# Where constant buffers are set, where weights are turned, and which PSUM banks row 0's projections use

**Profiler page.** How to read it: one execution, slowest core, us unless ns; L and a number is a source line. 1 busy time by engine, 2 the same in 40 slices (tenths; PEclk the granted TensorE clock), 3 DMA queues, 4 the chain that set the end, 5 groups by cost and what they waited for, 6 DMA issues and landing times. The chain is left out here.

```text
span 1479.7 us, 32861 instructions
## 1 busy us (share of the span) xinstructions
PE 1203.0 (81%) x8239; PEld 623.9 (42%) x8240; DVE 1123.5 (76%) x3348; ACT 897.8 (61%) x2012; POOL 662.6 (45%) x772
## 2 busy tenths in 40 slices
PE   5246379994379989989989989999999988839998
PEld 4135369992012223323323323323322322229998
DVE  6898476663388898898899889889889887136665
ACT  3257335561007777777777777777777777705555
POOL 3127775554144234535635635534544521154555
PEclk7555589996559999999999999999999999958999
DMA  8022423330332233133123123223323210023332
GB/s 243 0 84 103 132 74 100 103 101 26 71 65 58 40 64 80 43 53 90 56 53 87 57 65 69 67 58 66 72 54 66 67 44 7 18 73 99 102 103 81
DMA packets 92186, 107.04 MB, mean 72 GB/s; under 512 B 12523, under 2 KB 77348, under 8 KB 92068
## 3 DMA queue, kind: packets, MB, share of 16 engines
q1 hardware_dynamic: 77984, 76.79, 22.3%
q0 software_dynamic: 10752, 26.30, 5.3%
q10 hardware_dynamic: 3332, 2.56, 0.7%
HBM read 61.74 MB, written 43.07 MB: 71 GB/s over the span
## 5 line engine op out<-in xcount | busy, mean ns | idle before, releaser
L1123 DVE TENSOR_REDUCE neg<-p_max 128x1 f32<-128x512 f32 x1024 | 679.2, 682 | 123.4 <-PE p_max L1344 122.4
L1259 ACT ACTIVATE prob<-p_s 128x512 f32<-128x512 f32 x1024 | 563.0, 599 | 239.7 <-PE p_s L1316 232.1
L1344 PE MATMUL p_max<-k_t,q_t 48*128 48x512 bf16 x1024 | 336.4, 397 | 62.0 <-DVE neg L1123 36.4
L1316 PE MATMUL p_s<-q_t,k_t 64*128 64x512 bf16 x1024 | 334.2, 385 | 28.7 <-ACT prob L1259 27.4
L1330 PE MATMUL p_o<-prob,val 128*32 128x512 f32 x2048 | 273.4, 605 | 10.5 <-ACT o_t L1265 9.5
L837 ACT ACTIVATE hid<-p_hid,pack 128x128 f32<-128x128 f32 x576 | 164.2, 368 | 171.5 <-PE p_hid L797 171.5
L1344 PEld LDWEIGHTS p_max<-k_t,q_t 48*128 48x128 bf16 x1024 | 71.8, 94 | 387.5 <-DVE neg L1123 337.5
L797 PE MATMUL p_hid<-xn_t,w_blk 128*128 128x128 f32 x1152 | 157.1, 281 | 4.6 <-DVE w_blk L752 2.5
L806 PE MATMUL p_res<-w_sb,hid 128*128 x1152 | 156.3, 279 | 1.4 <-DVE res L764 1.1
L752 DVE COPY w_blk<-w_sb 128x512 f32 x144 | 74.7, 519 | 103.2 <-PE p_hid L797 78.9
L797 PEld LDWEIGHTS p_hid<-xn_t,w_blk 128*128 128x128 f32 x1152 | 144.4, 197 | 5.6 <-DVE w_blk L752 3.2
(11 more groups left out here) (225 smaller groups left out, 1548.0 us busy)
## 6 DMA issues: line engine op xcount, KB each, us to landing
x_blk<-sorted SPq DMA_DIRECT2D x144, 128.5 KB, 2.0
q_t<-kept SPq DMA_DIRECT2D x192, 64.0 KB
kept<-parts SPq DMA_DIRECT2D x31, 384.0 KB, 2.7
k_t<-kept SPq DMA_DIRECT2D x180, 64.0 KB
xb<-x SPq DMA_DIRECT2D x16, 256.0 KB, 3.8
xr<-x SPq DMA_DIRECT2D x16, 256.0 KB, 3.2
q_t<-neg_t SPq DMA_DIRECT2D x192, 4.0 KB
sorted<-pads SPq DMA_DIRECT2D x2, 1028.0 KB, 7.1
```

Of the source, the lines that this page charges most:

```text
L1123: dve.tensor_reduce(neg[:, j, 2 * g + a:2 * g + a + 1], max_bank(n)[:], AX.X, ALU.max, negate=True)\
L1259: act.activation(prob[s % 2][:, k, :], p_s[k % 2][:], ACT.Exp, scale=SCALE)\
L1316: pe.matmul(p_s[k % 2][:], k_t[b % 3][rows, h // 2, t * P:(t + 1) * P], q_t[b % 3][rows, h // 2, :], start=True, stop=True).then_inc(s_don ...
L1344: pe.matmul(max_bank(n)[:], q_t[b % 3][rows, g, j * P:(j + 1) * P], k_t[b % 3][rows, g, :], start=True, stop=True).then_inc(max_done, 1)
```

**Timings so far.**

| what | before |
|---|---|
| time, median of 3 | 1482.3 us |
| profiled execution | 1482.0 us, span 1479.7 us |
| busy share of PE, DVE, ACT, POOL | 81%, 76%, 61%, 45% |
| first and last scatter of `route` start | 103.23, 183.87 us |
| first four scatters of `experts(0)` start | 197.89, 200.91, 205.57, 208.53 us |
| first four scatters of `experts(1)` start | 1340.89, 1342.78, 1344.67, 1346.57 us |
| 4th projection of row 0 ends (363.74 + 2.07) | 365.81 us |
| memset of pads in `attention`; next GpSimd work | 1302.37 for 1.82; 1309.90 us |

**Reference program.**

```python
x = x + attn_a(layernorm(x))      # top 128 tokens of a row by router_w; output[t] = x[l-1-t] for those, else 0
x = x + moe(layernorm(x))         # e = argmax(x @ cent.T); x + relu(ln_e(x) @ W1[e] + b1[e]) @ W2[e] + b2[e]
x = x + attn_b(layernorm(x))      # 16 heads, rotary embedding, softmax(q k / sqrt(8)) v, w_out
x = x + moe(layernorm(x))
```

**Patch.**

- `setup`: VectorE sets `val` (three), `q_t[0]` and `k_t[0]` before its first wait for x; GpSimd fills the zeros of `pads` after its constants. `pads`, `val`, `q_t[0]` and `k_t[0]` become buffers that live from the start.
- `experts(0)`: GpSimd's clearing is gone. ScalarE issues four DMA copies, of `q_t[0]` and `k_t[0]` into the others, at blocks 8, 16, 24 and 32, and its loop starts after 36 blocks written out instead of 6.
- `route`: the turning of weights and table stands behind the last chunk; the table is widened by ScalarE instead of GpSimd.
- `attention`: row 0's five projections go to `p_b`, `p_a`, `p_s[0]`, `p_s[1]`, `p_o`; VectorE's rotation reads the two of the keys from PSUM, and ScalarE no longer copies them. The second fill of pads is gone.

```diff
@@ setup, GpSimd
                         pool.sem_inc(const_ready, 1)
+                        pool.memset(pads[:, :, 0:2 * D], 0.0).then_inc(rows_set, 1)
@@ setup, VectorE
+                        for k in range(3):
+                            dve.memset(val[k][:], 0.0).then_inc(val_set, 1)
+                        dve.memset(q_t[0][:].bitcast(F32), 0.0).then_inc(rows_set, 1)
+                        dve.memset(k_t[0][:].bitcast(F32), TWO_ONES).then_inc(rows_set, 1)
+                        dve.wait_ge(val_set, 3)
+                        for k in range(3):
+                            by_head = val[k][:, 0:TPB * H * NV].rearrange("p (j h d) -> p j h d", j=TPB, d=NV)
+                            dve.memset(by_head[:, :, :, DH:DH + 1], 1.0).then_inc(val_set, 1)
@@ route, TensorE (ScalarE's part moves in the same way)
+                        chunk(0)
+                        with pe.Fori(1, CHUNKS) as r:
+                            chunk(r)
                         pe.wait_ge(w_in, 48)
...
-                        chunk(0)
-                        with pe.Fori(1, CHUNKS) as r:
-                            chunk(r)
@@ route, ScalarE, behind the chunks
+                        act.wait_ge(w_in, 48)
+                        for n in range(2):
+                            act.activation(wide[:, n].rearrange("p j (r d) -> p j r d", d=DH),
+                                           rot[:, :, n * DH:(n + 1) * DH].unsqueeze(2).broadcast_to((P, TPB, H, DH)),
+                                           ACT.Copy).then_inc(wide_ready, 1)
                         act.wait_ge(w_done, 1)
@@ route, GpSimd
-                        fill_pads(pool, pads, pad_ready)
-                        hold(pool, w_in, 48, passed)
-                        for n in range(2):
-                            pool.tensor_copy(wide[:, n].rearrange("p j (r d) -> p j r d", d=DH),
-                                             rot[:, :, n * DH:(n + 1) * DH].unsqueeze(2).broadcast_to((P, TPB, H, DH)))\
-                                .then_inc(wide_ready, 1)
-                        hold(pool, pad_ready, 3, passed)
+                        pool.iota(pads[:, :, 2 * D].bitcast(I32), [[P, pads.shape[1]]], base=T, channel_multiplier=1)\
+                            .then_inc(pad_ready, 1)
+                        hold(pool, pad_ready, 2, passed)
@@ experts, ScalarE
+                            if n == 0 and isinstance(i, int) and i in (8, 16, 24, 32):
+                                of, k = ((q_t, 1), (q_t, 2), (k_t, 1), (k_t, 2))[i // 8 - 1]
+                                act.dma_start(of[k][:], of[0][:]).then_inc(rows_out, 16)
-                        over_blocks(act, RING, relu, 0)
+                        over_blocks(act, RING if n else 6 * RING, relu, 0)
+                        if n == 0:
+                            act.wait_ge(rows_out, 64)
@@ experts, GpSimd
-                        if n == 0:
-                            clear(pool, -1)
...
-                            if n == 0 and isinstance(i, int) and i < RING:
-                                clear(pool, i)
-                        over_blocks(pool, 0 if n else RING, send_and_clear, 0)
+                        over_blocks(pool, 0, send, 0)
@@ attention, GpSimd
-                            if c == B + 1:
-                                fill_pads(pool, pads, pad_ready)
@@ attention, rotate_and_split
-                    e.wait_ge(proj_ready, PROJ * b + 2 * k + 2)
-                    o.mark(e.tensor_tensor(by_cos[k][:], raw_t[k][0][:], turn_t[0][:], ALU.mult))
-                    o.run(e.tensor_tensor(by_sin[k][:], raw_t[k][1][:], turn_t[1][:], ALU.mult))
+                    raw = raw_t[k]
+                    if b == 0 and k == 1:
+                        raw = p_s
+                        e.wait_ge(proj_done, 3)
+                    else:
+                        e.wait_ge(proj_ready, PROJ * b + 2 * k + 2)
+                    o.mark(e.tensor_tensor(by_cos[k][:], raw[0][:], turn_t[0][:], ALU.mult))
+                    if b == 0 and k == 1:
+                        e.wait_ge(proj_done, 4)
+                    o.run(e.tensor_tensor(by_sin[k][:], raw[1][:], turn_t[1][:], ALU.mult))
@@ attention, TensorE, project (ScalarE's projected reads the same banks, and not those of the keys)
-                            shared("b", (proj_ready, PROJ * b + i + 1))
+                            p_proj = p_b
+                            if b == 0:
+                                p_proj = (p_b, p_a, p_s[0], p_s[1], p_o)[i]
+                                reader["b"] = (proj_ready, PROJ)
+                            else:
+                                shared("b", (proj_ready, PROJ * b + i + 1))
```

More of the change, by code:

```diff
@@ L191, in build @@
         passed = sem("passed")
-        val_set, rows_set = sem("val_set"), sem("rows_set")
+        val_set, rows_set, rows_out = sem("val_set"), sem("rows_set"), sem("rows_out")
         def setup():
@@ L434, in make_tables @@
             return dve.tensor_copy(block_r[:], blk_s[:, 2, :])
-        def fill_pads(pool, pads, ready):
-            pool.memset(pads[:, :, 0:2 * D], 0.0).then_inc(ready, 1)
-            pool.iota(pads[:, :, 2 * D].bitcast(I32), [[P, pads.shape[1]]], base=T, channel_multiplier=1).then_inc(ready, 1)
         def send_pads(queue, part, rows, pads, pads_known, pads_out):
@@ L472, in route @@
                 tables = table_memory(0, own)
-                pads = sb("pads", [P, E + DUMP, ROW], to=own)
                 p_t = [ps(f"p_t0_{k}", [P, L], to=own) for k in range(2)]
@@ L499, in _ @@
                     def _(sp):
-                        sp.wait_ge(pad_ready, 3)
+                        sp.wait_ge(pad_ready, 2)
                         for each in sorted_rows:
@@ L572, in _ @@
                         act.dma_start(wraw[:, 3, :], w_out).then_inc(w_in, 16)
+                        chunk(0)
+                        with act.Fori(1, CHUNKS) as r:
+                            chunk(r)
+                        act.wait_ge(w_in, 48)
[3 more added lines that the diff above has]
+                                           ACT.Copy).then_inc(wide_ready, 1)
                         act.wait_ge(w_done, 1)
@@ L584, in _ @@
                             act.activation(turn_t[n][:], p_wide[n][:], ACT.Copy).then_inc(turn_ready, 1)
[L585 to L588, removed]
+                        act.wait_ge(pad_ready, 2)
                         send_pads(act, 1, rows, pads, pads_known, pads_out)
@@ L680, in _ @@
                         pool.sem_inc(passed, 1)
[L682 to L696, removed]
         def experts(n, rows, dst):
@@ L847, in send @@
                                                     res[:, k % RING, :], None).then_inc(out_sent[k % RING], 16)
-                        if n == 0:
-                            clear(pool, -1)
-                        def send_and_clear(i, k):
-                            send(i, k)
-                            if n == 0 and isinstance(i, int) and i < RING:
-                                clear(pool, i)
-                        over_blocks(pool, 0 if n else RING, send_and_clear, 0)
+                        over_blocks(pool, 0, send, 0)
                         for k in range(RING):
@@ L900, in attention @@
                 tables = table_memory(1, own)
-                pads = sb("pads1", [P, E, ROW], to=own)
                 neg = sb("neg", [P, TPB, H], to=own)
@@ L938, in attention @@
                 tables_step, pads_known = sem("tables_step"), sem("x3_pads_known")
-                pad_ready, pads_out = sem("x3_pad_ready"), sem("x3_pads_out")
+                pads_out = sem("x3_pads_out")
                 taken_set, norm_step_done, h_ready, xn_ready = sem("taken_set"), sem("norm_step_done"), sem("x3_h_ready"), sem("x3_xn_ready")
@@ L1021, in _ @@
                         over_rows(sp, -3, row)
-                        sp.wait_ge(pad_ready, 2)
                         send_pads(sp, 0, rows, pads, pads_known, pads_out)
@@ L1235, in projected @@
                         def projected(b, i):
+                            p_proj = p_b if b else (p_b, p_a, p_s[0], p_s[1], p_o)[i]
                             act.wait_ge(proj_done, PROJ * b + i + 1)
@@ L1239, in projected @@
                                 need(act, o_done, STEPS * (b - 2))
+                                if b == 0:
+                                    act.wait_ge(rot_step0, 2)
                                 act.activation(by_head(val[b % 3])[:, :, :, 0:DH],
-                                               p_b[:].rearrange("p (j h d) -> p j h d", j=TPB, d=DH), ACT.Copy)\
-                                   .then_inc(proj_ready, 1)
+                                               p_proj[:].rearrange("p (j h d) -> p j h d", j=TPB, d=DH), ACT.Copy)\
+                                   .then_inc(proj_ready, 1 if b else 3)
                                 return
@@ L1248, in projected @@
```

(25 more changed lines are left out.)

**Effect.** Run time went down by 0.77%.

The kernel after the change takes 1470.08 us, the median of 4 runs (1469.44 to 1472.39), beside 1481.58 us for the kernel before (1480.82 to 1483.75). The ratio is 0.9923, with a 95% interval of 0.9907 to 0.9939. Faster was forecast, at 1469.6 us, which is 12.7 us less than the 1482.3 us that stood for the kernel before at that time; against the 1481.58 us here the gain is 11.5.

The account below looks back on a forecast made before the run. What bounds the kernel was said to differ by stage, with the change acting at stage starts: 4.2 + 6.5 + 2.5 + 0.5 - 1 = 12.7 us, so 1482.3 becomes 1469.6 us; range 1464 to 1475.

Parts of the forecast that it names:

- 4.2 us at route's start: First route: without GpSimd's memset and copies beside VectorE's chain, the first scatter and everything behind it come 4.2 us earlier.
- 6.5 in the first expert stage: First expert stage: without GpSimd's clearing, some 60 matmuls missing over three stretches return at 9 per us, about 6.5 us.
- 2.5 at attention's start: Attention's start: spare banks start VectorE's rotation sooner, but both halves share the transfers; taken as 2.5 us gained.
- the 1 us charged for setup: Setup: VectorE's memsets, 6 to 7 us of work, stand ahead of its first statistics; charged as 1 us lost.
- the four 1 MB copies would hide behind loads issued six blocks ahead: First expert stage: the DMA copies replacing GpSimd's clearing should cost nothing, with loads six blocks ahead.
- the keys' half would start 3.7 us sooner: Attention's start: VectorE begins its rotation when the third and fourth projections end, about 3.7 us sooner.
- the queries' half gain 0.7: Attention's start: GpSimd's query half gains only 0.7 us and shares the transfers with VectorE's half.
- Pads in attention: Near attention's end: the pads' memset is followed by an idle GpSimd; removing it gains 0.5 us.
- The feared exclusion of the two engines at the start: Setup: VectorE's and GpSimd's memsets exclude one another, 4 us late; part of the slower case of about 1488.6 us, chance 0.02.

**Why the prediction was right, by errors that cancelled.**

The time lay within 0.5 us of the forecast 1469.6 us, but of its three large terms (4.2 us at route's start, 6.5 in the first expert stage, 2.5 at attention's start) only the first was sized right. The expert stage gave far less, attention's start somewhat more, the 1 us charged for setup came to 0.1, and some 2 us of luck with TensorE's clock came on top. In this document's pair of traces the gain of 11.6 us is made up of 4.1 at route's start, 1.6 in the expert stage, 3.4 at attention's start, 2.1 where TensorE's clock rose sooner, and small differences for the rest.

- **Route's start, said to gain 4.2 us: 4.1.** It was argued that VectorE's 8-element copy lasted 3.66 us because of GpSimd's memset, and that GpSimd's back-to-back scatters would pass the gain on. The first scatter came 4.01 us earlier and the last 3.98, which is 4.1 from a stage that itself began 0.1 late. With the memset put back alone, the copy took 3.66 us again, and from its start to the first scatter it took 27.87 us instead of 24.49; the memset is 3.4 of the 4.1 us, GpSimd's two copies of the rotary table, beside which VectorE's next additions took 2.92 instead of 2.19 us, the rest. The section "Who interferes with whom" of the Trainium skill's page "SBUF — State Buffer" says that VectorE's copies can run in modes that need the port pair that it shares with GpSimd, and that the one who comes second is blocked for the other's whole instruction. The trace agrees in the length of the blocking (3.66 beside 3.54 us, and 0.29 with the memset gone). It does not show the order: the copy's record begins before the memset's, at 74.63 against 74.73 us, but behind that of a GpSimd iota at 74.61.
- **The first expert stage, said to gain 6.5 us: 1.6 from its first to its last result, 2.7 by the lead at its end.** The step that failed is that the four 1 MB copies would hide behind loads issued six blocks ahead. With them the stage took 141.93 us (up to 142.30 in three more kernels that have them); with the copies left out of it, 136.28 us, that is 5.65 less; with the same bytes in 32 slices of 128 KB, 136.04 us. The clearing was undersized too: with GpSimd's clearing put back the stage took 144.85 us, 8.57 more than with neither. The estimate had counted missing matmuls over 30 us of either stage, some 60 of them. From each stage's first matmul the trace of the kernel before has 171 and 233 in 30 us, so the count was right, but the lag was not yet complete: over 40 us it is 251 and 321, 70 missing or 7.8 us at the same 9 per us. By block, the twelfth result came 29.20 us behind the first before and 21.14 in the kernel without clearing and copies, 8.1 us less. The mechanism was right: a weight-block copy of 0.43 us took 3.95 beside GpSimd's 3.53 us memset. The net effect of both, put back by one edit, was 2.9 us (144.85 - 141.93). Against the kernel before, whose stage took 143.55 us, it was 1.6; the difference lies in the last 60 blocks and was not explained. The lead over the kernel before grew by 2.7 us, from 3.98 us at the last scatter of the route to 6.70 at the stage's last result, but 1.1 of that came ahead of the first result, where TensorE's clock rose sooner.
- **How the copies cost it.** TensorE hardly waits for block loads in the kernel after, as its waits from 200 to 270 us show:

```profile
PEld p_res L795 <- issue: 5.6, 11, 1.0
PE p_res L795 <- issue: 2.5, 5, 0.8
PEld p_xn L779 <- DMA x_blk<-sorted: 0.5, 2, 0.3
```

(columns: engine, what it was about to do, what it waited for, us in total, times, longest.) Loads account for 0.5 us; the rest is idle time ahead of a block's second group of matmuls, with nothing in the profile to end it. Without the copies, and with sliced ones, the same stretch has 0.9 us of such idle time on PEld, none on PE, and no wait for loads. In the kernel's code that group begins with a register load of the block's expert. So how far ahead the loads are issued was the wrong thing to reckon with. What the burst holds up, that register load or something else, was not isolated.
- **Attention's start, said to gain 2.5 us: 3.4 between first projection and first maxima.** It was said that the keys' half would start 3.7 us sooner and the queries' half gain 0.7. Against the first projection the keys' parts left 4.4 us sooner (14.07 instead of 18.50 us) and the queries' 0.9 (14.58 instead of 15.48). With the projections back in one bank the kernel was 7.1 us slower than the whole change, and with five banks but the keys copied out first 4.4 us slower. Over the eight kernels traced, the first maxima come 33.4 to 35.7 us behind the first projection where VectorE reads the keys from PSUM (five kernels), and 37.3 to 40.4 where it does not (three). So the term is real, but single pairs of traces give anything from 1.6 to 6.9 us, because the transfers behind it took 19.7 to 24.9 us; that 2.5 us was too little is likely and not shown.
- **Pads in attention, said to gain 0.5 us: none.** GpSimd's next work behind that memset started 10.35 us earlier than before, and VectorE's reciprocal ahead of it was already 10.34 us earlier (1289.39 instead of 1299.73). The memset had filled idle time only.
- **Setup, charged 1 us: 0.1.** VectorE's memsets of `q_t[0]` and `k_t[0]` took 1.76 us each beside GpSimd's own of 3.51 us, without delaying one another, and VectorE's last one ended at 7.44 us, just before x arrived. The feared exclusion of the two engines at the start did not happen between memsets. The section "Who interferes with whom" of the Trainium skill's page "SBUF — State Buffer" says that a VectorE instruction with at most one SBUF input outside its two-port modes does not contend with GpSimd; the trace agrees (GpSimd's memset 3.51 us here, 3.54 before).
- **Not foreseen: 1.2 us behind the first maxima** (11.6 - 10.36). Most of it, 1.0 us, came at the start of the second expert stage, where TensorE's matmuls ran at the lower clock level (1.2 GHz) for less long: from the first one, at 1321.79 us, to the first group of eight in 1.06 us, at 1326.72, is 4.9 us, at a granted clock of 0.53; before, from 1332.49 to the first in 1.09 us, at 1339.41, it is 6.9 us, at 0.50. In both the engine had been idle for 15 us, and ran at 0.99 to 1.00 afterwards. Nothing in the change acts there, and over the eight kernels traced that stretch varies from 4.9 to 8.0 us: this is luck, as are the 1.1 us at the first expert stage's start (6.92 us from its first matmul to the first group at full speed before, 5.75 after).

**Main cause of the 11.5 us:** GpSimd's memsets no longer lie beside VectorE's copies in the stretches that set the end. Taking GpSimd's memset and copies away there brought 4.1 us at route's start, 3.4 of it the memset's, and 8.1 to 8.6 us in the first expert stage, of which four bursts of copying took 5.7 back and about 1 us is not explained; reading row 0's keys straight from PSUM gave another 3.4 us in this pair of traces. Some 2 us of the traces' 11.6 are luck with the clock.

**What to carry to other kernels.**

Look for short VectorE copies whose duration equals that of a GpSimd instruction beside them, and move the GpSimd work to a stretch where VectorE waits for input or does other kinds of work; here 6.5 us of VectorE's memsets in setup's wait for x cost 0.1 us. Where a large on-chip copy must run beside a full pipeline, issue it in slices of the size of the pipeline's own loads: here 4 MB in 32 slices cost nothing and in four pieces 5.7 us. Count a disturbance by the intervals of the work items, until these are regular again; a fixed window that ends too early misses part of it, here 62 missing matmuls in 30 us and 70 in 40. Before a microsecond in a single pair of traces is put down to a change, look whether the same stretch varies as much between kernels that share its code.

**What the runs showed that was not expected.**

- A burst of 1 MB on one queue slowed TensorE almost without TensorE waiting for data: intervals between results of 2.76 and 2.77 us instead of 1.9, with 0.5 us of TensorE's idle time from 200 to 270 us put down to loads.
- VectorE's product of the keys with the table took 0.69 us with one input in PSUM, and 1.09 to 1.69 us with both in SBUF, beside GpSimd's work on the queries. The sum behind the products, with both inputs in SBUF, took 0.69 us as well where GpSimd's instruction had just ended, and 1.28 us beside one in the kernel with only the pads' memset put back. So a projection read from PSUM in place saved more here than the copy out of it.
- With banks enough for the projections to follow one another, the granted clock rose within them: 0.50 during the first two, 0.71 during the third and fourth, which took 2.65 us together, and 1.00 in the fifth. Before, with gaps between them, it was 0.50 in each of the first four, and each took 2.04 to 2.07 us. By itself this gained nothing: the kernel that kept it, but copied the keys out first, was 4.4 us slower than the change.
- The same 2.62 MB at attention's start took 19.7 to 24.9 us in different kernels and runs, and 21.8 and 24.9 us in two kernels with the same code there.
